# A soft router between two stages: deviations spread by TensorE, expert weights turned and expanded by 32-row tiles, halves fetched earlier

**Trace summary.** One profiled execution on the slowest core, in us unless ns is written; L12 is line 12 of the kernel. 1 busy time (PEld: TensorE's weight loads), 2 busy tenths in 40 slices (PEclk: granted clock), 3 DMA queues, 4 the chain that ended last, 5 costly groups with the idle time before them and its releaser, 6 DMA issues. The chain is left out here.

```text
span 925.5 us, 29817 instructions
## 1 busy us (share of the span) xinstructions
PE 807.1 (87%) x13088; PEld 423.2 (46%) x13088; DVE 573.1 (62%) x843; ACT 476.7 (52%) x657; POOL 308.8 (33%) x297
## 2 busy tenths in 40 slices
PE   4898599999999989678999779699986699999996
PEld 2232276767767766323333223276662433333332
DVE  5436277767757766368677555377771067777776
ACT  3244276777667766445555656322221255555553
POOL 4134543624534423204333354373553440000000
PEclk9889699999999999769999999899996699999998
DMA  4200310001001001010000220143321011111111
GB/s 103 31 16 13 114 50 27 5 7 58 4 12 54 5 15 49 13 46 1 1 2 1 69 70 1 35 139 103 90 84 57 23 36 47 46 47 47 46 47 35
DMA packets 39778, 38.12 MB, mean 41 GB/s; under 512 B 21025, under 2 KB 25282, under 8 KB 39650
## 3 DMA queue, kind: packets, MB, share of 16 engines
q1 hardware_dynamic: 38578, 34.35, 13.3%
q10 hardware_dynamic: 1072, 1.86, 0.6%
HBM read 20.21 MB, written 7.60 MB: 30 GB/s over the span
## 5 line engine op out<-in xcount | busy, mean ns | idle before, releaser
L1985 ACT ACTIVATE se_a<-se_p,cols 128x512 f32<-128x512 f32 x128 | 92.6, 774 | 78.0 <-PE se_p L1938 78.0
L1175 DVE TENSOR_REDUCE na_rowmax<-na_ps 128x16 f32<-128x1024 f32 x64 | 78.1, 1220 | 75.7 <-PE na_ps L1051 75.7
L2005 DVE SCALAR_TENSOR_TENSOR se_a<-se_p,cols,z 128x1024 f32<-128x1024 f32 x64 | 82.2, 1284 | 62.9 <-PE se_p L1948 62.9
L1530 DVE TENSOR_TENSOR me_gw<-me_pc,z 128x1024 f32<-128x1024 f32 x64 | 78.3, 1224 | 62.5 <-PE me_pc L1353 41.5
L911 POOL TENSOR_TENSOR z<-na_k,const 128x512 f32<-128x512 f32 x64 | 64.5, 1039 | 142.5 <-ACT na_k L1115 142.5
L1401 ACT ACTIVATE z<-me_p,cols 128x512 f32<-128x512 f32 x128 | 80.9, 685 | 44.2 <-PE me_p L1341 39.7
L1341 PE MATMUL me_p<-z,moe_w 64*64 64x512 f32 x512 | 82.8, 626 | 21.2 <-ACT z L1401 21.2
L481 POOL TENSOR_TENSOR n_sq<-h 128x512 f32<-128x512 f32 x64 | 68.4, 1074 | 95.4 <-DVE h L833 42.9
L1368 PE MATMUL me_py<-me_gw,w_out 64*64 64x512 f32 x512 | 90.0, 601 | 0.5 <-DVE me_gw L1530 0.5
L516 POOL TENSOR_TENSOR z<-h,n_bc 128x512 f32<-128x512 f32 x62 | 78.8, 1282 | 19.9 <-DMA n_bc<-n_spread 19.9
L1178 DVE TENSOR_TENSOR z<-na_ps,na_rowmax 128x1024 f32<-128x1024 f32 x64 | 78.4, 1225 | 2.2
(11 more groups left out here) (288 smaller groups left out, 1353.0 us busy)
## 6 DMA issues: line engine op xcount, KB each, us to landing
n_bc<-n_spread SPq DMA_DIRECT2D x128, 128.0 KB, 3.0
z<-z SPq DMA_DIRECT2D x32, 128.0 KB, 2.5
se_zswap<-z SPq DMA_DIRECT2D x32, 128.0 KB, 2.3
out<-se_rows SPq DMA_DIRECT2D x16, 256.0 KB, 2.1
n_spread<-n_rstd SPq DMA_DIRECT2D x13, 256.0 KB, 2.0
const<-in_const ACTq DMA_DIRECT2D x1, 967.0 KB, 7.3
const<-in_const ACTq DMA_DIRECT2D x1, 562.0 KB, 4.2
f_w<-in_L_ffn_W SPq DMA_DIRECT2D x4, 128.0 KB
```

Of the source, the lines that this page charges most:

```text
L1175: nc.vector.tensor_reduce(rowmax[b][:], scored, AX, ALU.max).then_inc(s_max, 1)
L1530: nc.vector.tensor_tensor(gw[at.k % 2][:], p_c[:], g[at.n % 4], ALU.mult).then_inc(s_gw, 1)
L1985: nc.scalar.activation(a1[at.k % 2][:, e2, :], hidden(at.n, e2)[:], ACT.Relu, scale=col(s, "f1_g1", 2 * ep + e2), bias=col(s, "f1_be1", 2 ...
L2005: nc.vector.scalar_tensor_tensor(out=a2[at.k % 2][:], in0=p_2[:], scalar=col(s, "f1_be2", ep), in1=s.f1_w[:, ep, :].unsqueeze(1).broadcast ...
```

**Timings so far.**

| What | us |
|---|---|
| time, median of 3 runs (lowest to highest) | 923.39 (921.79 to 927.95) |
| the profiled execution's own time | 927.25 |
| its span, first to last instruction | 925.5 |
| TensorE matmul busy | 807.1 (87%) |
| VectorE busy | 573.1 (62%) |
| ScalarE busy | 476.7 (52%) |
| GpSimd busy | 308.8 (33%) |
| last deviations ready (end of ScalarE's line 1740) | 701.22 |
| first matmul of the experts | 733.61 |

**Computes.**

```python
def _L1_ffn_ref(x, Wr, br, W1, b1, g1, be1, m1, v1, W2, b2, g2, be2, m2, v2, Wo, bo):
    feat = jnp.mean(x, axis=0)
    w = jax.nn.softmax(feat @ Wr + br, axis=-1)
    h = jnp.einsum('bfd,edh->bfeh', x, W1) + b1
    h = jax.nn.relu(_bn(h, g1, be1, m1, v1))
    h = jnp.einsum('bfeh,ehk->bfek', h, W2) + b2
    h = jax.nn.relu(_bn(h, g2, be2, m2, v2))
    y = jnp.einsum('bfeh,ehd->bfed', h, Wo) + bo
    return jnp.einsum('bfed,fe->bfd', y, w)

...
    h = h + _L1_ffn_ref(_layernorm(h, axis=-1), ...)
```

**Patch.** The last four pairs' deviations no longer go through memory: a matmul with a constant matrix `near` of ones spreads two rows of `rstd` over 128 partitions, for four pairs in four 32-row tiles of TensorE, and VectorE multiplies all four pairs. After the softmax the weights are copied into 32 columns for each pair of experts instead of 64 columns for each expert, turned by four transposes, and expanded by four matmuls of 32x128 tiles with the constant `pick`. The shift comes from a matrix `shift` with one row for each expert, made early out of `f1_wdup`, in one matmul with the turned weights. The fetch of the first two swapped pairs moves from the expert block to the start of the router block, into buffers that the decayed attention had used. Two constants of 128 and 38 columns are added.

```diff
+    near = np.zeros((4, 32, 2, D))
+    for b in range(2):
+        near[:, 2 * LAST + b, b, :] = 1.0
+    c["near"] = near.reshape(128, 128)
+    c["half_of"] = np.zeros((128, 38))
+    c["half_of"][0:D, 6] = c["half_of"][D:, 7] = 1.0
...
             normal(NP - 5)
-            sp.wait_ge(s.n_rstd, quad(3, LAST))
-            hop(sp, s, 3, LAST)
...
         def _(sp):
-            sp.wait_ge(s.n_hop[LAST], hop_done(3, LAST))
-            for p in ENDS:
-                sp.wait_ge(s.n_z, nth(3, p - 4))
-                spread(sp, s, 3, p, LAST)
+            for p in range(2):
+                fetch_swapped(sp, s, p)
...
         def _(pool):
-            for p in ENDS[0::2]:
-                pool.wait_ge(s.n_bc[p % 4], spread_done(3, p))
-                scaled(nc.gpsimd, s, p).then_inc(s_z, 1)
+            nc.gpsimd.memset(copies[:], 0.0).then_inc(s_zero, 1)
...
         def _(te):
+            for j in range(4):
+                mm = nc.tensor.matmul(p_wide[j][:], const(s, "near")[group(j), :], s.rstd[group(j), LAST, :], start=True, stop=True, skip_group_check=True)
+            mm.then_inc(s_near, 1)
...
+            for p in range(ENDS[0]):
+                sums_of(p)
             nc.tensor.matmul(p_scale[:], const(s, "mean128"), s.bn_diag[:].rearrange("p e n -> p (e n)"), start=True, stop=True).then_inc(s_scale, 1)
...
+            for ep in range(EP):
+                mm = nc.tensor.matmul(p_shift[0:32, 0:128], s.const[:, at - 2 * ep:at - 2 * ep + 32], s.f1_wdup[:, ep, :, :].rearrange("p a b -> p (a b)"),
+                                      start=(ep == 0), stop=(ep == EP - 1), skip_group_check=True)
+            mm.then_inc(s_shift, 1)
+            te.wait_ge(s_z, 4)
+            for p in ENDS:
+                mm = sums_of(p)
+            mm.then_inc(s_sums, 1)
...
-            te.wait_ge(s_v, 7)
-            for ep in range(EP):
-                for c in range(4):
-                    nc.tensor.matmul(ps[1 + ep][:, c, :], wide_w[:, c, 2 * ep:2 * ep + 2, :].rearrange("p a b -> p (a b)"), const(s, "ident"),
-                                     start=True, stop=True).then_inc(s_p, 1)
+            te.wait_ge(s_copies, 1)
+            for c in range(4):
+                mm = nc.tensor.transpose(p_sums[:, c * 128:c * 128 + 128], copies[:, c, :, :].rearrange("p j n -> p (j n)"), const(s, "ident"))
+            mm.then_inc(s_turned, 1)
+            te.wait_ge(s_by_expert, 1)
+            pick = const(s, "pick").rearrange("p (s e n) -> p s e n", s=2, e=EP)
             for ep in range(EP):
-                te.wait_ge(s_a, ep + 3)
-                nc.tensor.matmul(ps[5][:].rearrange("p a b -> p (a b)"), s.f1_wdup[:, ep, :, :].rearrange("p a b -> p (a b)"), s.f1_w[:, ep, :],
-                                 start=(ep == 0), stop=(ep == EP - 1)).then_inc(s_p, 1)
+                mm = nc.tensor.matmul(p_wide[ep][:], pick[group(ep), ep % 2, ep, :], by_expert[group(ep), :], start=True, stop=True, skip_group_check=True)
+            mm.then_inc(s_wide, 1)
+            te.wait_ge(s_shift, 2)
+            nc.tensor.matmul(p_shift[:], shift[:], by_expert[0:32, :], start=True, stop=True, skip_group_check=True).then_inc(s_shifted, 1)
...
         def _(sc):
+            sc.wait_ge(s_shift, 1)
+            nc.scalar.activation(shift[:], p_shift[0:32, 0:128], ACT.Copy).then_inc(s_shift, 1)
...
+            nc.scalar.activation(by_expert[:], p_sums[:], ACT.Copy).then_inc(s_by_expert, 1)
+            sc.wait_ge(s_wide, 1)
+            for ep in (0, 2):
+                nc.scalar.activation(s.f1_w[:, ep, :], p_wide[ep][:], ACT.Copy)
...
         def _(ve):
+            ve.wait_ge(s_near, 1)
+            for p in ENDS:
+                v.tensor_tensor(row(s.z, p), p_wide[p % 4][:], row(s.h, p), ALU.mult).then_inc(s_z, 1)
...
-            step(v.tensor_copy(wide_w[:].rearrange("p a b c -> p (a b) c"), w[:].rearrange("p a b -> p (a b)").unsqueeze(2).broadcast_to([128, 4 * NE, D])))
+            v.tensor_copy(copies[:, :, :, 0:NE], w[:].unsqueeze(2).broadcast_to([128, 4, EP, NE])).then_inc(s_copies, 1)
+            ve.wait_ge(s_wide, 1)
+            for ep in (1, 3):
+                v.tensor_copy(s.f1_w[:, ep, :], p_wide[ep][:])
+            ve.wait_ge(s_shifted, 1)
+            v.tensor_copy(s.f1_r, p_shift[:])
...
-        swapped = sb("zswap", [128, T])
+        swapped, FETCHED = s.swapped, 16 * NP
...
             def fetch(at):
-                k, z = at.k, row(s.z, at.n)
-                sp.wait_ge(s_w1, done(EP * at.n - (EP + 1)))
-                for x in range(2):
-                    sp.dma_start(swapped[k][half[x], :], z[half[1 - x], :]).then_inc(s_zin[k], 16)
+                if at.n >= 2:
+                    sp.wait_ge(s_w1, done(EP * at.n - (EP + 1)))
+                    fetch_swapped(sp, s, at.n)
```

More of the change, by code:

```diff
@@ L33 @@
 NQ = NB // 4
+LAST = NP // 4 - 1
 HID = 2 * D
@@ L57, in window_start @@
     return min(max(t * QT - KW // 2, 0), TG - WIN)
-CONST_PARTS = [("ident", 128), ("dft", 4 * 2 * NF), ("group", 4), ("block", 128), ("cos", T), ("sin", T), ("own", 32), ("place", 60), ("batch", NQ), ("house", 128), ("reflect", D), ("others", 38), ("kept", 1), ("mean128", 128),
+CONST_PARTS = [("ident", 128), ("dft", 4 * 2 * NF), ("group", 4), ("block", 128), ("cos", T), ("sin", T), ("own", 32), ("place", 60), ("batch", NQ), ("house", 128), ("reflect", D), ("others", 38), ("kept", 1), ("near", 128), ("half_of", 38), ("mean128", 128),
                ("decay", 128), ("chunk_q", 128), ("chunk_k", 1), ("winmask", 4 * WIN), ("headmask", HL), ("vmask", 18), ("rank", NE), ("route_mean", NE),
@@ L473, in quad @@
     return NP // 4 * stage + n + 1
-LAST = NP // 4 - 1
 def square(nc, s, p):
@@ L1798, in sb, with ps, sem @@
             return ctx.enter_context(nc.sbuf_tensor("sr_" + name, shape, F32))
+        def ps(name):
+            return ctx.enter_context(nc.psum_tensor("sr_" + name, [128, T], F32))
+        def sem(name):
+            return ctx.enter_context(nc.semaphore("sr_" + name))
         logits, w = sb("logits", [128, 4, NE]), sb("w", [128, 4, NE])
         top, total = sb("top", [128, 4]), sb("total", [128, 4])
-        wide_w, sums = sb("wide", [128, 4, NE, D]), sb("sums", [128, T])
-        ps = [ctx.enter_context(nc.psum_tensor(f"sr_p{k}", [128, 4, 128], F32)) for k in range(6)]
@@ L1804, in soft_router @@
-        p_sums = ctx.enter_context(nc.psum_tensor("sr_psums", [128, T], F32))
-        p_scale = ctx.enter_context(nc.psum_tensor("sr_pscale", [128, T], F32))
-        s_p, s_v, s_a, s_z, s_scale = [ctx.enter_context(nc.semaphore("sr_" + x)) for x in ("pe", "dve", "act", "z", "scale")]
+        copies, by_expert, shift, sums = sb("copies", [128, 4, EP, 32]), sb("by_expert", [128, T]), sb("shift", [32, 128]), sb("sums", [128, T])
+        p_sums, p_scale, p_small, p_shift, *p_wide = [ps(x) for x in ("psums", "pscale", "psmall", "pshift", "pwide0", "pwide1", "pwide2", "pwide3")]
@@ L1807, in soft_router, with group @@
+        s_scale, s_shift, s_near, s_z, s_sums, s_summed, s_logits, s_link, s_exp, s_zero, s_copies, s_turned, s_by_expert, s_wide, s_weights, s_shifted = [
+            sem(x) for x in ("scale", "shift", "near", "z", "sums", "summed", "logits", "link", "exp", "zero", "copies", "turned", "by_expert", "wide", "weights", "shifted")]
         block = ctx.enter_context(nc.Block())
-        ENDS = range(NP - 4, NP)
+        ENDS = range(4 * LAST, NP)
+        def group(j):
+            return slice(32 * j, 32 * j + 32)
@@ L1823, in _ @@
         @block.tensor
         def _(te):
-            nc.tensor.matmul(p_scale[:], const(s, "mean128"), s.bn_diag[:].rearrange("p e n -> p (e n)"), start=True, stop=True).then_inc(s_scale, 1)
[L1826 to L1830, removed]
@@ L1831, in _ @@
-            mm.then_inc(s_p, 1)
-            te.wait_ge(s_a, 1)
-            for c in range(4):
-                nc.tensor.matmul(ps[0][:, c, 0:NE], sums[:, c * 128:c * 128 + 128], const(s, "route_mean"), start=True, stop=True).then_inc(s_p, 1)
-            te.wait_ge(s_v, 7)
-            for ep in range(EP):
-                for c in range(4):
-                    nc.tensor.matmul(ps[1 + ep][:, c, :], wide_w[:, c, 2 * ep:2 * ep + 2, :].rearrange("p a b -> p (a b)"), const(s, "ident"),
-                                     start=True, stop=True).then_inc(s_p, 1)
@@ new lines, in sums_of @@
+            def sums_of(p):
+                return nc.tensor.matmul(p_sums[group(p % 4), :], s.f1_wr, row(s.z, p), start=(p < 4), stop=(p >= ENDS[0]), skip_group_check=True)
+            for p in range(ENDS[0]):
+                sums_of(p)
+            nc.tensor.matmul(p_scale[:], const(s, "mean128"), s.bn_diag[:].rearrange("p e n -> p (e n)"), start=True, stop=True).then_inc(s_scale, 1)
+            at = CONST_AT["half_of"][0] + 6
+            for ep in range(EP):
+                mm = nc.tensor.matmul(p_shift[0:32, 0:128], s.const[:, at - 2 * ep:at - 2 * ep + 32], s.f1_wdup[:, ep, :, :].rearrange("p a b -> p (a b)"),
```

(39 more changed lines are left out.)

**Outcome.** The edit saved 1.2% of the run time.

The changed kernel takes 914.58 us (median of 8 runs, 911.95 to 920.42); the kernel before, run beside it, 926.12 us (median of 8, 921.79 to 932.11). The ratio is 0.9879, with a 95% interval from 0.9843 to 0.9914: about 11 us less of 926.

What follows compares the result with a forecast made beforehand. Engines wait in one serial chain between attention and experts, with TensorE binding its front after the change; 3.3 + 1 + 3.7 + 3 - 0.3 = 10.7 us saved gives 912.7 us, between 909.2 and 916.2.

Steps and rivals of the forecast that it cites:

- Every microsecond removed there reaches the end: Between last deviations (701.2 us) and first expert matmul (733.61 us): engines wait in one chain, so removed time shortens the whole.
- The deviations, 3.3 us with the logits: Last sums end near 711.2 us instead of 713.75, logit matmuls take about 1.1 us instead of 1.88: 3.3 us saved.
- The copies, 1 us: After the softmax, which stays: its 1.23 us expansion becomes a quarter microsecond, 1 us saved.
- Turning, expanding and shift, 3.7 us: Weights and shift after the softmax: 10.6 us become 6.9 us at half clock, 3.7 us saved.
- The fetch, 3 us: Fetch of swapped halves leaves the 3.6 us gap before the first expert matmul; 0.6 us block change remains, 3 us saved.
- The larger constants, 0.3 us lost at the start: At the kernel's start: a larger constant load may cost 0.3 us.
- The rival, by which matmuls on different 32-row tiles run one after another: Spreads and expansion don't overlap, 10 us more; colder expert start adds 1.5 us: 924.5 us; no chance of its own.

**Why the prediction was right, and what in its sum was off.**

**The main cause.** The change makes one serial chain shorter, the one between the attention and the experts in which every engine waits for another: 18.92 us from its first matmul to the first expert matmul instead of 31.59. These 12.67 us are most of the 13.9 us by which the profiled span fell, and they agree with the timed ratio of 0.9879 (0.9843 to 0.9914), 8 to 14.5 us of 926. Kernels that add the change piece by piece show the shares. Counted from the moment when the last deviations are ready, on which the transfer through memory hangs, the time to the first expert matmul was 32.39 us before and is 19.65 with the whole change. The new way to turn and expand the weights and to make the shift, with the shift's four early matmuls kept out of the wait for the last deviations, takes it to 26.60 us (5.79 less); these four matmuls put inside that wait, to 24.70 (1.90 less, of which 1.69 because the last sums and the logit matmuls then run at TensorE's full clock); the early fetch, with the scale matmul moved behind the first sums, to 23.13 (1.57 less); the deviations spread by TensorE instead of through memory, to 19.65 (3.48 less). The steps are of one profile each, and the last can be off by over a microsecond, as the paragraph on the deviations shows. The timed ratios of the kernels to the kernel before, 0.9947, 0.9907, 0.9930 and 0.9879, have intervals of 0.003 to 0.0036 either way: the first step is clear of them and the last just so, the second and the third are too small for them to order (the third even points the other way), and there the trace carries it.

**"Every microsecond removed there reaches the end": right.** From the first expert matmul to the end of the span it took 191.89 us before and 191.71 after (191.0 to 192.3 in the profiles of the six other kernels). Nothing was given back.

**The deviations, 3.3 us with the logits: 4.27 us came (3.47 to the end of the last sums, 0.80 in the logits), partly by luck.** The mechanism was right: the transfer disappears, TensorE's queue binds, and the gain rests on the clock. VectorE had all four products ready 2.4 us before TensorE got to the last sums. The prediction let the clock rise after six busy microseconds; in this profile it rose after 3.2, and the twelve sums took 3.33 us. The kernel with the spread by TensorE alone begins with the same matmuls; there the clock rose after 5.8 us, and the twelve sums took 4.65. Of the eight kernels profiled two had the early rise (2.9 and 3.2 us after the router's first matmul) and six the late one (5.8 to 6.1 us). So the forecast had the usual case, and some 1.3 us of the 4.27 are the early rise, which the change did not bring (an estimate from the two rows); how often it comes in the timed runs isn't shown. The clock is a cause of its own all the same, and worth 1.63 us of the 4.27: three matmuls without use, put into the wait of the old kernel, cut the way to the last sums and the logits by 0.81 and 0.82 us, and the kernel ran at 0.9965 (0.9936 to 0.9995) of its time. The Trainium skill, on its page "TensorE: Matmul & The Clock Gate", section "HAM oscillation — how this bites in real kernels", says that a wait for a transfer between bursts of matmuls lets the clock fall and makes the next burst start slow, and advises an order of work that keeps the engine busy. The trace agrees: the last sums took 1.93 us behind a wait of 3.06 us, and 1.07 behind one of 1.88.

**The copies, 1 us: right.** 1.01 us, from 1.23 us for 2,048 copied elements to 0.23 for 128.

**Turning, expanding and shift, 3.7 us: mis-sized; 4.82 us came.** The turning was put at 1.75 us, about what four of the old turning matmuls took at half clock (their groups were copied 1.70 us apart). Four transposes leave only four records where four matmuls leave eight; they took 0.66 us at full clock here, and 1.11 us at half clock in the three other kernels that have them. The expansion took 2.09 us and the shift 1.91, at half clock as assumed.

**The fetch, 3 us: about right; 2.57 us came.** What remains of the gap before the experts, the change of block, takes 1.06 us and not the 0.6 assumed.

**The larger constants, 0.3 us lost at the start: not seen.** The first constants grew from 967 to 1,050 KB and landed in 7.1 us instead of 7.3; the first matmul that uses them began at 3.72 us instead of 3.82.

**The rival, by which matmuls on different 32-row tiles run one after another (924.5 us; its own terms, 10 and 1.5 us on top of 912.7, give 924.2): wrong.** Four expansion matmuls on four tiles took 2.09 us, the single shift matmul of the same shape, at the same half clock, 1.91. The Trainium skill, on its page "TensorEngine Tiling (Array Packing)", section "Key Properties", says that different tiles load weights and multiply in parallel; these two rows agree.

**The sum.** 11.0 us of the chain were forecast (10.7 with the constants) and 12.67 came in the profiles: 0.97 more in deviations and logits, 1.12 more in turning, expanding and shift, 0.43 less in the fetch. The first of these is no more than what the early rise of the clock gave. The predicted 912.7 us is the 923.39 us of three runs of the kernel before, less the sum; eight runs of it gave 926.12, from which the same sum leads to 915.4. The measured 914.58 us lies inside the range of 909.2 to 916.2 either way.

**What to carry to other kernels.**

In a serial stretch between two stages, price each small matmul at either clock: work that TensorE has to do anyway is best put into its wait for a transfer, since it keeps the clock up for what follows (four matmuls that nothing waited for were worth 1.7 us by their place alone: with them in the wait the last sums and the logit matmuls took 1.06 us each, with them behind it 1.93 and 1.88). A transfer through memory that only spreads a few rows can be one matmul with a constant matrix of ones, and four matmuls with 32 rows each cost about the time of one when they sit on different tiles. When several small gains meet in one chain, take their sum from the whole: here the three parts alone gave 3.72 us (the spread), 7.69 (the weights) and 2.32 (the fetch), 13.73 together, and the whole 12.67. Two of them, each alone, brought the last sums and the logits to full clock, about 1.7 us that the whole gains only once. The whole falls short by 1.06 us and not by 1.7; single profiles leave about a microsecond open, so the size of the overlap isn't settled. And count each kernel from the event that its chain hangs on: from the first matmul instead of the deviations, the weights' part looked 0.6 us larger.

**What the hardware showed that was not expected.**

- Added work made a kernel faster: three matmuls whose result nobody reads, 2.84 us of TensorE, in a wait of 3 us; the kernel ran at 0.9965 (0.9936 to 0.9995) of its time, and the last sums and logits alone gave back 1.63 us.
- The first router matmul began between 699.79 and 704.95 us in the eight profiles, with nearly the same code in front of it. The 1.05 us by which the changed kernel came to this point earlier than the one before lie inside this spread and are not put down to the change.
- The clock rose 2.9 to 3.2 us after the router's first matmul in two of the eight profiles and 5.8 to 6.1 us after it in six, two pairs of them with the same matmuls up to there (the old kernel late, with its wait filled early; the spread by TensorE alone late, the whole change early). It is worth some 1.3 us where TensorE's queue binds (an estimate: the same twelve sums took 3.33 us with the early rise and 4.65 with the late one), and nothing here shows what decides it.
- The clock at the start of the experts differs from kernel to kernel: in the one with the early fetch alone the first expert round ran at full clock (eight records in 1.09 us), in the changed kernel at half clock (1.98 us), and there the window from 726 to 728 us is still at half clock. What a busier end of the router would give back there wasn't tried.
